# B times delta x as full-size TensorE products for half of the half-steps, a quarter of the decay on VectorE, limbs through DRAM

### What does this kernel compute?

```python
def _ssm_layer(x, A_log, Dp, W_dbc, W_dt, b_dt):
    A = -jnp.exp(A_log)                                   # 64 channels e x 64 states n
    dbc = jnp.einsum('ble,ce->blc', x, W_dbc)
    delta, Bm, Cm = jnp.split(dbc, [DT_RANK, DT_RANK + N_STATE], axis=-1)
    delta = jax.nn.softplus(jnp.einsum('blr,er->ble', delta, W_dt) + b_dt)
    dA = jnp.exp(delta[..., None] * A)
    dBx = (delta * x)[..., None] * Bm[:, :, None, :]
    ...                                                   # h[t] = dA[t] * h[t-1] + dBx[t]
    y = jnp.einsum('blen,bln->ble', hs, Cm)
    return y + Dp * x
for i in range(NUM_LAYERS):
    x = _ssm_layer(x, A_log[i], D[i], W_dbc[i], W_dt[i], b_dt[i])
    if i < NUM_LAYERS - 1:
        b, l, d = x.shape
        x = x[:, :l // 2 * 2].reshape(b, l // 2, 2, d).mean(axis=2)
```

### Which lines change?

It does four things. (1) In even half-steps, the first half of a time step's sequence pairs, TensorE forms B times delta x itself: `um` holds, for a pair of sequences, the limbs of B against those of delta x on 72 rows, and one matmul with the B limbs as weights gives 256 columns of finished product; VectorE has no multiplication there. In odd half-steps the spreading of delta x and the multiplication stay, the spreading now in four matmuls of 256 columns. (2) Of each even half-step GpSimd takes three quarters of the decay product, VectorE the fourth (`decay_quarter`). (3) The limbs of B, delta x and delta are stored to DRAM and loaded again, broadcast, into `um`, `rdx` and `row`. (4) The operands of the 24 delta steps (`al`, `row`) take all 128 rows of the array, 72 of them in use, where they took 32; the weights for A are loaded by layer. The state's layout puts the half-steps apart by sequence pairs, where it had put them apart by channels, and y's store is one group of five DMAs a chunk where it was two. The diff, cut:

```diff
-DX_STEPS = (0, 2, 4, 7, 9, 11, 14, 16, 18, 21)
-Y_STEPS = (1, 3, 6, 8, 12, 14, 17, 19)
+DX_STEPS = (0, 2, 5, 7, 10, 12, 15, 17, 20)
+Y_STEPS = (1, 4, 6, 9, 11, 14, 16, 19)
...
-        hb = [sb(f"h{k}", [128, T, PAIRS, HALF]) for k in range(3)]
-        row = [sb(f"row{k}", [128, 16, 2, COLS], BF16) for k in range(3)]
-        al = sb("al", [128, 3, 16, 128], BF16)
+        hb = [sb(f"h{k}", [128, 8, T, 4, HALF]) for k in range(3)]
+        row = [sb(f"row{k}", [128, 16, COLS], BF16) for k in range(2)]
+        al = sb("al", [128, HALF, 128], BF16)
+        um = [sb(f"um{k}", [128, 6, HALF, T * 4], BF16) for k in range(2)]
+        rdx = [sb(f"rdx{k}", [128, 16, T * 16], BF16) for k in range(2)]
...
+            def limbs_out(c, c0):
+                k, there = c0 % 2, snap(sp, c * 32 + 32)
                 sp.wait_ge(S["s_p2"], c + 1)
-                for r in LIMB9:
-                    if r % 3 == 0:
-                        sp.dma_start(row[k][r:128:16, :, :, :], d3[:, r // 3, :]).then_inc(s_row[k], 16)
-                    else:
-                        sp.dma_start(row[k][r:128:16, :, 0, :], d3[:, r // 3, zone]).then_inc(s_row[k], 16)
+                for f in range(2):
+                    sp.dma_start(ud[k, :, :, 80 * f:80 * f + 80].rearrange("j n x -> n j x"), d3[:, f, :, :]).then_inc(S["s_ud"], 16)
+                for v in range(2):
+                    sp.dma_start(ub[k, v].rearrange("l x n g -> n (l x) g"), d3[:, 2 + 2 * v].rearrange("p l (x g) -> p (l x) g", x=4)).then_inc(S["s_us"], 16)
+                sp.dma_start(ux[k].rearrange("l n x -> n l x"), d3[:, 3]).then_inc(S["s_ux"], 16)
+                sp.wait_ge(S["s_ud"], there)
+                for j in range(3):
+                    src = ud[k, j].rearrange("(g e) x -> g (e x)", e=16).unsqueeze(0).broadcast_to([3, 8, 16 * COLS])
+                    sp.dma_start(row[k][24 * j:24 * j + 24, :, :], src).then_inc(s_row[k], 16)
+
+            def limbs_in(c, c0):
+                k, there, free, loaded = c0 % 2, snap(sp, c * 32 + 32), snap(sp, c * SLOTS - SLOTS), snap(sp, c * 16 + 16)
+                sp.wait_ge(S["s_us"], there)
+                wait(sp, S["s_dxb"], free, (c0 - 1) * SLOTS)
+                for b in range(2):
+                    src = ub[k, 1].rearrange("l x (b n) g -> b (l x) (n g)", b=2)[b].unsqueeze(0).broadcast_to([3, 12, HALF * T * 4])
+                    sp.dma_start(um[k][b:72:2, 4 + b, :, :], src).then_inc(s_um[k], 16)
+                for x in range(4):
+                    for b in range(2):
+                        src = ub[k, 0, :, x].rearrange("l (b n) g -> b l (n g)", b=2)[b].unsqueeze(1).broadcast_to([3, 3, HALF * T * 4])
+                        sp.dma_start(um[k][2 * x + b:72:8, x, :, :], src).then_inc(s_um[k], 16)
+                sp.wait_ge(S["s_ux"], loaded)
+                sp.dma_start(rdx[k][0:24, :, :], ux[k].rearrange("l (r e) x -> (l r) (e x)", e=16)).then_inc(s_rdx[k], 16)
...
# GpSimd
+                    t, f = s // 2, s % 2
+                    mine = 3 if f == 0 else 4
+                    now = half_step(hb[k], t, f)[:, 0:mine].rearrange("p x a e -> p x (a e)")
...
# VectorE
+            def decay_quarter(p, p0, k, t):
+                now = hb[k][:, 3, t, :, :]
+                before = hb[(k + 2) % 3][:, 3, T - 1, :, :] if t == 0 else hb[k][:, 3, t - 1, :, :]
...
+                    nc.vector.tensor_tensor(now, now, before, ALU.mult).then_inc(S["s_v"], 1)
...
-                        nc.vector.tensor_tensor(psX[:, s % 2], psX[:, s % 2], b_t, ALU.mult).then_inc(S["s_m"], 1)
...
-                        nc.vector.tensor_tensor(now, now, psX[:, s % 2].rearrange("p e n -> p n e"), ALU.add).then_inc(S["s_h"], 1)
+                        if f == 0:
+                            new = psX[:, s % 2].rearrange("p c (x y) -> p x c y", x=4)
+                            now = now.rearrange("p x (c a) e -> p x c (a e)", c=2)
+                        else:
...
+                            nc.vector.tensor_tensor(spread, spread, b_t, ALU.mult).then_inc(S["s_m"], 1)
+                            new = psX[:, s % 2].rearrange("p c (e x a) -> p x a (c e)", x=4, a=4)
...
+                        nc.vector.tensor_tensor(now, now, new, ALU.add).then_inc(S["s_h"], 1)
+                        if f == 0 and t + 1 < T:
+                            decay_quarter(p, p0, k, t + 1)
...
# TensorE
-                for v in (0, 1):
-                    q = 2 * (s % 2) + v
-                    r = slice(32 * q, 32 * q + 32)
-                    last = nc.tensor.matmul(psX[:, s % 2, 16 * v:16 * v + 16, :], sel[r, :], row[k][r, :, 1, t * PAIRS:(t + 1) * PAIRS],
-                                            start=True, stop=True)
+                for j in range(4):
+                    if f == 0:
+                        g = 4 * t + j
+                        out = psX[:, s % 2, j // 2, :].rearrange("p (x f) -> p x f", x=4)[:, :, HALF * (j % 2):HALF * (j % 2) + HALF]
+                        last = nc.tensor.matmul(out, um[k][:, 4:6, :, g].rearrange("p b n -> p (b n)"), um[k][:, 0:4, :, g], start=True, stop=True)
+                    else:
+                        one = rdx[k][:].rearrange("p e (x t a) -> p t e x a", x=4, t=T)[:, t]
+                        last = nc.tensor.matmul(psX[:, s % 2, j // 2, 256 * (j % 2):256 * (j % 2) + 256], sel[:, j, :], one, start=True, stop=True)
...
-                    last = nc.tensor.matmul(psD[i % 2][:, v * COLS:(v + 1) * COLS], al[r, l, j + v, :], row[k][r, j + v, 0, :], start=True, stop=True)
+                    last = nc.tensor.matmul(psD[i % 2][:, v * COLS:(v + 1) * COLS], al[:, 16 * q + j + v, :], row[k][:, j + v, :], start=True, stop=True)
```

More of the change, by code:

```diff
@@ L97, in ssm @@
         ZEROED = 7
-        ROWS = 9 * 16
+        ROWS = 3 * 16
+        PRODUCTS = 10 * 16
         turn = [0]
@@ L108, in plan @@
                     b -= 1
-                n = (b - a + 1) // 3
+                n = (b - a + 1) // 6
                 out.append(("loop", a, n))
                 nxt = FIRST[l + 1] + 2 if l < 2 else TOTAL + 2
-                out += [("one", p) for p in range(a + 3 * n, nxt)]
+                out += [("one", p) for p in range(a + 6 * n, nxt)]
             return out
@@ L127, in run @@
                         turn[0] = i
-                        for j in range(3):
-                            period(i * 3 + (a + j), (a + j) % 3, layers(a + j), a + j)
+                        for j in range(6):
+                            period(i * 6 + (a + j), (a + j) % 3, layers(a + j), a + j)
         def wait(eng, s, value, least):
@@ L169, in load_y @@
                 chunks = min(2, CHUNKS[l - 1] - 2 * n0)
-                at_row, at_x = snap(sp, n * (2 * COLS)), snap(sp, n * 2)
+                at_x = [snap(sp, n * 2 + v) for v in range(chunks)]
+                at_t = [snap(sp, (n * 2 + v) * T) for v in range(chunks)]
                 stored = snap(sp, (n * 2 + (FIRST[l - 1] + chunks)) * 80)
@@ L175, in load_y @@
                 wait(sp, S["s_xs"], used, c0 - FIRST[1])
-                sp.wait_ge(s_y[0], stored)
-                sp.wait_ge(s_y[1], stored)
+                sp.wait_ge(S["s_y"], stored)
                 if l == 2:
                     sp.wait_ge(S["s_x1s"], x_stored)
-                rows = y_dram[l - 1].rearrange("t p f -> (t p) f")
-                sp.dma_start(yld[:, 0:chunks * YT // 2, :],
-                             rows[bass.ds(at_row, chunks * COLS), :].rearrange("(i r) f -> r i f", r=YROWS)).then_inc(S["s_yl"], 16)
@@ L203, in store_y @@
-            def store_y(c, c0, half, l):
-                at_t, there = [snap(sp, (c - FIRST[l]) * T + t) for t in range(T)], snap(sp, c * YG + (2 * half + 2))
+                for v in range(chunks):
+                    for a in range(2):
+                        sp.dma_start(yld[:, 2 * a + v, :], y_dram[l - 1][bass.ds(at_t[v], T), 16 * a:16 * a + 16, :]).then_inc(S["s_yl"], 16)
+                    sp.dma_start(xprev[:, :, v, :], x_dram[l - 1][bass.ds(at_x[v], 1), :, :].rearrange("c p (a x) -> (c p) a x", a=8)).then_inc(S["s_xp"], 16)
@@ new lines, in store_x @@
+            def store_x(c, c0, l):
+                at_c = snap(sp, c - FIRST[l])
+                if l == 1:
+                    there = snap(sp, c - (FIRST[1] - 1))
+                    sp.wait_ge(S["s_xin"], there)
+                else:
+                    there = snap(sp, c - (FIRST[2] - 1))
+                    sp.wait_ge(S["s_xq"], there)
+                src = xin[c0 % 3] if l == 1 else xq
+                sp.dma_start(x_dram[l][bass.ds(at_c, 1), :, :].rearrange("c p n -> (c p) n"), src[:]).then_inc(S["s_x1s"], 16)
@@ L206, in store_y @@
+            def store_y(c, c0, l):
+                at_t, there = [snap(sp, (c - FIRST[l]) * T + t) for t in range(T)], snap(sp, c * YG + YG)
                 sp.wait_ge(S["s_ev"], there)
                 for t in range(T):
-                    dst = y_dram[l][bass.ds(at_t[t], 1), 16 * half:16 * half + 16, :]
```

(125 more changed lines are left out.)

184 lines of the change are left out of this document (106 added, 78 removed).

### What does the profiler show before the change?

The page is one execution under the profiler, slowest core; times in us unless marked ns, Lnnn a source line. Parts: engine busy times, 40 slices in busy tenths (PEclk is TensorE's granted clock), DMA queues, the critical chain, the costliest instruction groups (busy, mean ns, idle before and its releaser), DMA issues. The chain is left out here.

```text
span 8151.5 us, 154645 instructions
## 1 busy us (share of the span) xinstructions
PE 7012.8 (86%) x43998; PEld 2910.6 (36%) x43998; DVE 7214.7 (89%) x8001; ACT 4746.2 (58%) x10919; POOL 6165.6 (76%) x2676
## 2 busy tenths in 40 slices
PE   6888888888888888888888888888888888859979
PEld 2333333333333333333333333333333333236645
DVE  6999999999999999999999999999999999843358
ACT  5666666666666666666666666666666666523322
POOL 6888888888888888888888888888888888800000
PEclk9555555555555555555555555555555555565569
DMA  1011010010110101101111111111111111120000
GB/s 28 24 25 25 23 25 25 24 25 23 26 25 23 25 24 25 25 23 26 29 38 36 36 36 36 37 37 38 36 37 37 36 37 36 26 35 0 0 2 14
DMA packets 579385, 221.95 MB, mean 27 GB/s; under 512 B 361722, under 2 KB 579037, under 8 KB 579294
## 3 DMA queue, kind: packets, MB, share of 16 engines
q1 hardware_dynamic: 579294, 220.82, 10.9%
HBM read 56.87 MB, written 33.95 MB: 11 GB/s over the span
## 5 line engine op out<-in xcount | busy, mean ns | idle before, releaser
L266 POOL TENSOR_TENSOR h<-h 128x1024 f32<-128x1024 f32 x2624 | 6104.9, 2345 | 935.5 <-DVE h L303 791.1
L405 ACT ACTIVATE h<-psD 128x480 f32<-128x480 f32 (+1 forms) x6312 | 3526.0, 589 | 2182.2 <-PE psD L485 2160.7
L303 DVE TENSOR_TENSOR h<-h,psX 128x1024 f32<-128x1024 f32 x2630 | 3210.3, 1221 | 298.8 <-POOL h L266 211.1
L485 PE MATMUL psD<-row,al 32*128 32x160 bf16 x16832 | 2837.2, 317 | 466.3 <-ACT h L405 435.9
L298 DVE TENSOR_TENSOR psX<-psX,bt 128x1024 f32<-128x1024 f32 x2630 | 3221.0, 1225 | 13.1 <-issue 8.9
L497 PE MATMUL psC<-h,cz 128*32 128x320 f32 x16832 | 2628.4, 717 | 5.4 <-DVE h L303 3.0
L485 PEld LDWEIGHTS psD<-row,al 32*128 32x128 bf16 x16832 | 1386.0, 116 | 2050.5 <-ACT h L405 1683.7
L428 PE MATMUL psX<-row,sel 32*128 32x512 bf16 x5260 | 1530.4, 578 | 364.5 <-DVE h L303 330.8
L428 PEld LDWEIGHTS psX<-row,sel 32*128 32x128 bf16 x5260 | 268.5, 98 | 1901.9 <-DVE h L303 1147.5
L497 PEld LDWEIGHTS psC<-h,cz 128*32 128x32 f32 x16832 | 414.9, 137 | 514.3 <-issue 360.8
L702 POOL TENSOR_TENSOR hT<-hx,hT 128x352 f32 (+1 forms) x17 | 15.7, 925 | 668.6 <-ACT hx L921 668.6
(11 more groups left out here) (123 smaller groups left out, 3849.8 us busy)
## 6 DMA issues: line engine op xcount, KB each, us to landing
row<-d SPq DMA_DIRECT2D x789, 80.0 KB
row<-d SPq DMA_DIRECT2D x1578, 40.0 KB
y<-ysb SPq DMA_DIRECT2D x2630, 8.0 KB, 1.7
yld<-y SPq DMA_DIRECT2D x112, 160.0 KB, 2.4
xin<-xT_in SPq DMA_DIRECT2D x150, 80.0 KB, 1.8
xprev<-xT_in SPq DMA_DIRECT2D x75, 160.0 KB, 2.5
x<-xin SPq DMA_DIRECT2D x113, 80.0 KB, 2.2
xprev<-x SPq DMA_DIRECT2D x37, 160.0 KB, 2.5
```

Source lines behind the costliest of these rows:

```text
L266: nc.gpsimd.tensor_tensor(now, now, before, ALU.mult).then_inc(S["s_u"], 1)
L303: nc.vector.tensor_tensor(now, now, psX[:, s % 2].rearrange("p e n -> p n e"), ALU.add).then_inc(S["s_h"], 1)
L405: nc.scalar.activation(hb[ke][:, :, :, e0:e0 + ne].rearrange("p t n e -> p (t n) e"), psD[i % 2][:, 0:ne * COLS].rearrange("p (e c) -> p c ...
L485: last = nc.tensor.matmul(psD[i % 2][:, v * COLS:(v + 1) * COLS], al[r, l, j + v, :], row[k][r, j + v, 0, :], start=True, stop=True)
```

### How fast was the old version?

| | |
|---|---|
| median of 3 runs | 8154.4 us (8152.33 to 8155.27) |
| the profiled execution | 8153.25 us, span 8151.5 us |
| VectorE (DVE) busy | 7214.7 us, 89% |
| TensorE (PE) busy | 7012.8 us, 86% |
| GpSimd (POOL) busy | 6165.6 us, 76% |
| ScalarE (ACT) busy | 4746.2 us, 58% |
| mean granted TensorE clock | 0.566 of full speed |
| DMA | 579385 packets, 221.95 MB |

### Faster or slower?

New time over old: 1.205, so slower.

The changed kernel takes 9825.53 us (9822.49 to 9841.71), the kernel before 8154.19 us: a ratio of 1.205 (95% interval 1.203 to 1.208), 1671 us more. The profiled execution has a span of 9839.8 us.

A forecast was written before the change was run, and what follows sets the result against it. VectorE was to bound the kernel at 21.3 us a chunk; 1.8 us idle made 23.1, and 1.3 us for DMA trips and TensorE's swings 24.4, 2.8 less. Over 263 chunks about 730 us saved: 7420 us, between 7000 and 8150.

The forecast's parts named there:

- The trip of the limbs: At the chunk's start: limbs' two DMA trips with many 40-byte pieces, with TensorE's swings, cost 1.3 us a chunk.
- The TensorE term: Spreading matmuls: four of 256 columns take about 1.0 to 1.2 us; ten such add 4 to 5 us to 24.43.
- The quarter on VectorE: VectorE's five added quarter products of the decay: 0.35 us each, 1.8 us a chunk in all.
- the forecast 21.3: VectorE's work a chunk: 25.40 us, less 6.1 for five multiplications, plus 1.8 for quarters and 0.3 for limb subtractions.
- the sum over elements: VectorE's quarter product priced as a quarter of 1.22 us plus a fixed part, 0.35 us.
- TensorE's clock rose: TensorE, nearly always busy, is granted full clock for part of each chunk, so that it binds near VectorE.
- five multiplications less would relieve VectorE: On VectorE, five of a chunk's ten multiplications go, 6.1 us less work.
- 23.1 us plus losses: Chunk time: VectorE's 21.3 us with today's 1.8 us idle; 1.3 us for DMA trips and TensorE's swings makes 24.4.
- the forecast had 20.5: GpSimd's work a chunk falls by an eighth, from 23.26 to 20.5 us.
- The way to the other side: Clock stays at half or DMA trips delay chunks: 29 us a chunk, about 8630 us; chance of slower 0.21.
- the clock stays at half: TensorE gets no full clock and needs about 29 us a chunk, more than before; kernel about 8630 us.

### Why was the prediction wrong?

The forecast was 7420 us, 9% faster; measured were 9825.5 us, 20.5% slower, 1671 us. The main cause is three costs of the new arrangement, which meet in every chunk, and the largest is the trip of delta's limbs through DRAM (555 us when it alone is undone). Undone one at a time they gave back 555 us (delta's rows straight from SBUF), 427 us (the operand that streams through TensorE in even half-steps read from neighbouring elements) and 281 us (all of the decay back on GpSimd); all three together 1605 us, 96% of the loss, at 8220.8 us. Together they give more than the 1263 us of their sum, because each hid a part of the others: with the other two already undone, the rows were worth 749 us (8970.2 to 8220.8) and the decay 388 us (8608.3 to 8220.8), and with the rows direct the operand was worth 662 us (9270.7 to 8608.3). The runs with the operand's edit take the same amount of data from neighbouring places, so they pair other values: they price the stride, and are not kernels that one could use.

**The trip of the limbs.** The prediction gave 1.3 us a chunk for the limbs' two DMA trips and the swings of TensorE's clock together. This step failed most: with the rows direct and nothing else changed, a chunk was 2.1 us shorter (555 us over 263), with the other two costs undone 2.8 us. The prediction did not lay the trip beside the time there was for it. The rows must be there when the next chunk's first delta step begins, and they can't leave before the last limb subtraction. Before, 7.5 us lay between the two and TensorE waited for rows 14.1 us in the whole execution; in the changed kernel it is 12.3 us, of which TensorE waits 2.0, and with the operand and the decay undone it waited 5.4 us a chunk. Asking for the rows ahead of the stores of B's and delta x's limbs, which go in small pieces, gave 328 of the 555 us, and 206 of the 749, so the order is a part; the rest went only with the hop through DRAM. The stores of B's and delta x's limbs, which have the 40-byte pieces that the prediction named, aren't on this path except by their order.

**The TensorE term.** The prediction priced the four matmuls of 256 columns that each half-step needs at 1.0 to 1.2 us at half clock. That held for the odd half-steps (1.03 us, and 0.63 us at full clock). The even ones took 2.02 us, at either clock, a matmul every 0.46 us, 1.8 ns a column: with time step and sequence innermost in `um`, one channel's value lies 40 bytes from the next channel's, and the pace is that of the operand's reads, not of the clock. With neighbouring elements its mean fell from 639 to 334 ns; with neighbouring weights instead it stayed at 632 ns and the kernel at 9830.9 us. The step that failed is the pace: it was taken from a matmul that reads neighbouring elements and applied to one that doesn't, though the diff showed `um[k][:, 0:4, :, g]`. The Trainium skill says in SBUF — State Buffer (in the section Door 1: The DMA port swizzle) that accesses get full bandwidth while they stay in one 16-byte line, and pay where each goes to a new one. The traces agree: single elements 40 bytes apart are slow, and the odd half-steps' operand, in runs of four neighbours (8 bytes), is not.

**The quarter on VectorE.** The prediction priced VectorE's quarter of the decay at 0.35 us by elements. That was near for one that is not held up: the 256 of 1312 that began with no product of GpSimd under way took 0.43 us. The other 1056 took 0.42 to 2.08 us, 0.99 in the mean. In 3000 to 4000 us the mean of all was 0.93 us, and 1.41 us when the other two costs were gone. The five of a chunk are 2.9 us over their price, nearly all of the 3.1 us by which VectorE, at 24.4 us a chunk, missed the forecast 21.3. GpSimd's three quarters took 1.99 us, not the 1.76 of three quarters of 2.345. So the move gave GpSimd 0.36 us and cost VectorE 0.93 to 1.41 us each time. VectorE's additions and multiplications, which have one operand in PSUM, stayed at 1.22 to 1.23 us beside GpSimd in every run; the product of two SBUF tensors did not. The Trainium skill's SBUF — State Buffer (Who interferes with whom) states just that: a VectorE instruction with two SBUF inputs contends with a GpSimd instruction that reads SBUF, and one with at most one does not. By that rule the sum over elements could not hold.

**What was right.** TensorE's clock rose: it was granted 0.775 on average where it had been 0.566. In the changed kernel that helped little, for TensorE was busy 28.5 us a chunk even so, much of it in the even half-steps' operand, whose pace the clock does not change; with the three costs undone it was busy 19.8 us a chunk at a clock of 0.89. That five multiplications less would relieve VectorE: in that run, where it has no quarter of the decay either, it is busy 19.6 us a chunk, where before it had 24.9.

**What bound the gain.** The forecast took VectorE as the bound and counted a chunk at 23.1 us plus losses. But GpSimd was at 23.2 us, and the only relief that the change gives it is the quarter: it came to 21.7 us a chunk, where the forecast had 20.5, and the two engines' contention costs more than that. With the three costs undone, the quarter among them, GpSimd is busy 89% of a stretch of the first layer and a chunk takes 26.0 us, 0.7 under the kernel before: even cleared of its costs the change had little to gain. In the second and third layer that run still takes 28.5 us a chunk against 26.8 before, which more than uses up what the first layer gained, and it ends 67 us slower. No run was made on what holds it there, but the trace shows the rows again: TensorE waits 3.4 us a chunk for them, against 1.5 in the first layer, and in one chunk of the second layer SyncE asked for them 2.8 us after they were ready (1.8 us in the median of 60 chunks there), being still busy with the chunk's other transfers, where in the first layer it was 0.03 us. Whether the new layout or the larger products add to it is open.

**The way to the other side** was named in part: "the DMA trips hold up each chunk's start" was right as a mechanism, "the clock stays at half" was wrong, and 8630 us was too little because the trip comes together with the strided operand and the contention, which it left out.

### What carries over to other kernels?

Where a change takes work off the busiest engine, look at the next one (here GpSimd, 23 of 27 us) before counting the saving. Price an operation by a row with the same access pattern and the same neighbours: a stride in the operand that streams through TensorE (2.02 us for 1.03), or a second SBUF operand on VectorE while GpSimd works (0.93 us and more for 0.43), can double it. And lay every transfer that the next chunk waits for beside the time between its source being ready and its first use, 7.5 us here, before giving it a second hop; and look at what else its queue has to issue just then.

### What did the runs show of the hardware?

- bf16 matmuls whose streaming operand takes 2 bytes of every 40 follow each other every 0.46 us for 256 columns (four in 2.02 us), with the clock granted at half or at full; with runs of four neighbours they follow the clock (four in 1.03 and 0.63 us). The same stride in the weights costs only 30 ns of a hidden load.
- A VectorE product of two SBUF tensors, 128x256 float32, takes 0.43 us if none of GpSimd's is under way when it begins, and up to 2.08 us if one is; GpSimd's product of 768 columns takes 1.80 to 2.10 us in that kernel, 1.99 in the mean.
- Three causes worth 555, 427 and 281 us one by one were worth 1605 us together. Undoing one at a time understates causes that meet at one seam.
